# A conditioned two-layer feed-forward kernel: eight LoRA groups written out over three slots of rows, one weight load moved in the load queue, and a one-part convolution for the first tile

## The chip, the cores and the metric

The kernel runs on one core of one Trainium2 chip. The metric is the device time of one execution in microseconds, given as the median of several executions; lower is better.

## The reference

The input is x of 64 x 32 x 512 (batch, head, length; 2048 rows of 512). Layer 0 filters every row with a state-space kernel, written here as a causal convolution, masks it by a length for each batch, and adds a gated feed-forward of it. Layer 1 adds a gated feed-forward of width 1376 whose three matrices each have a LoRA term chosen by the batch's index, and then a quantised 512 x 512 layer with GELU.

```python
# layer 0
dtA = A * dt[:, None]
K   = 2.0 * einsum('hn,hnl->hl', Ct, exp(dtA[:, :, None] * arange(L))).real
y   = irfft(rfft(x, n=2*L) * rfft(K, n=2*L)[None], n=2*L)[..., :L] + x * D[:, None]
y   = y * (arange(L) < length[:, None])[:, None, :]
x1  = x + (silu(y @ w1.T) * (y @ w3.T)) @ w2.T
# layer 1, with the LoRA row of each batch
g   = x1 @ W_gate.T + 0.5 * (x1 @ A_gate[i].T) @ B_gate[i].T
u   = x1 @ W_up.T   + 0.5 * (x1 @ A_up[i].T)   @ B_up[i].T
h   = silu(g) * u
z   = x1 + ... + h @ W_down.T + 0.5 * (h @ A_down[i].T) @ B_down[i].T
# then a normalised, quantised 512 x 512 layer with GELU, added to z
```

## The kernel before

All five engines have a program of their own, in the order in which it is written, and wait on one another by semaphores; there is no planner. Products are made in about fp32 accuracy: every operand is split into a high half (ScalarE rounds it) and a low half (VectorE subtracts), and `mm3` issues three matmuls, high by high, high by low and low by high, at lines 190 to 192. Rows are handled in four tiles of 512 (`NT`), weights in chunks of two 128-wide blocks.

**The first tile.** A tile is 8 heads, convolved in four pairs of heads. TensorE multiplies the pair's Toeplitz rows (`toep_hi`, `toep_lo`) with the input's halves (`conv`, lines 764 and 766): `toep_lo` by the high half goes to part 0 of a PSUM bank, `toep_hi` by both halves at once to parts 0 and 1. So ScalarE copies part 1 out (`conv_part`, line 1177), VectorE adds part 0 to it (line 1729) and multiplies by the length mask (line 1731), ScalarE makes the high half (`conv_high`) and VectorE the low one (`low_half`, line 1719). For the first tile there is other work between on VectorE: low halves of the Toeplitz rows and of the weights. When the four low halves are there, TensorE begins the gate matmuls of chunk 0.

**The LoRA groups.** Between the two layers, x1 (after layer 0) is split by groups of 8 batches (256 rows), and each group is multiplied with its batches' 128 rows of A_gate and A_up. The rows of group g come by DMA from `by_group` into `ar_raw`, which has two slots; ScalarE makes `ar_hi`, VectorE `ar_lo` (`split`, lines 1149 and 1575). TensorE makes the 24 matmuls, VectorE masks the product into `tm` (line 2046), ScalarE makes `t_hi`, VectorE `t_lo` (line 2050), and the x1 rows two groups ahead are split (`x1_high`, `x1_low`; lines 1386 and 2055). Groups 0 and 1 and groups 6 and 7 are written out as `pair(...)`; groups 2 to 5 are a loop with two rounds. VectorE's order for a group is:

```python
split(1 - u, i + u)            # ar_lo of the group after
tm   = t_bank * lmask          # waits for TensorE
t_lo = tm - t_hi               # waits for ScalarE's t_hi
a_lo = x1b - a_hi              # two groups ahead, waits for ScalarE's a_hi
```

Two blocks of gate and up matmuls (`gate_up_main`) stand between the groups on TensorE, to be completed later by the LoRA part (`gate_up_rows`), which needs `b_hi` and `b_lo`, the split rows of B that POOL gathers into `lr_raw` after the last `ar_lo`. `lr_raw` lies over slot 0 of `ar_raw`.

**The load queue.** SP issues nearly all transfers, in its written order. Behind the groups it loads the down-projection's LoRA rows (`ad_raw`; `down_rows(r)` waits for `ad_lo` of the round before), four of them, and then the weights `raw[:, 1]` of the second block of layer 1 (`w1[3]`). The half chunk (one block, four tiles) runs in that time; at its last tile ScalarE and VectorE split `raw[:, 1]` (`next_gate_up`), and then the B rows of the next round (`b_split`).

Of the kernel before, what the change touches and what calls it, by code (L numbers as in the profile page):

```python
# [28 lines left out]
GB = P // RANK  # L29
NG = BATCH // GB  # L30
# [23 lines left out]
def build(nc, x_t, par, d_row, length, idx, w0, sc0, w1, tab_t, tab_l, tab_bd, wq, bias, rowbase, out):  # L54
    with ExitStack() as top:
# [59 lines left out]
        with ExitStack() as hidden_unrounded:  # L115
            scope[0] = hidden_unrounded
            h_f = sb("h_f", [P, 4, TT])
            scope[0] = top
        h_hi = sb("h_hi", [P, 2, TT], F32R)
# [36 lines left out]
        with ExitStack() as same_place:  # L156
            scope[0] = same_place
            ypart = sb("ypart", [P, 2, 2, KB * BATCH])
        scope[0] = top
# [28 lines left out]
        def mm3(pe, out_ap, st_hi, st_lo, mv_hi, mv_lo, start, stop, skip=False):  # L188
# [35 lines left out]
        c_a, c_ah, c_al, c_tp, c_tm, c_th, c_tl = ([sem(f"{n}{i}") for i in range(2)] for n in (  # L224
            "c_a", "c_ah", "c_al", "c_tp", "c_tm", "c_th", "c_tl"))
# [130 lines left out]
        def group_rows(u):  # L356

            return ar_raw[:, u].rearrange("p (b j r) -> p j b r", b=GB, r=RANK)

        def split_rows(t, u):  # L360

            return t[:, u].rearrange("p j (b r) -> p j b r", r=RANK)
# [49 lines left out]
        with nc.Block() as block:  # L412
            @block.sync
            def _(sp):
# [113 lines left out]
                for g in range(2):  # L528
                    projection_rows(g)
# [41 lines left out]
            def _(pool):  # L571
# [102 lines left out]
                for i in range(2):  # L674
                    pool.wait_ge(c_al[i], NG // 2)
# [47 lines left out]
            def _(pe):  # L723
# [17 lines left out]
                def conv(t):  # L741

                    pe.wait_ge(s_xl, t + 1)
                    for q in range(4):
# [10 lines left out]
                        if j >= 2:  # L755
                            pe.wait_ge(s_cadd, j - 1)
# [129 lines left out]
                def pair(i):  # L886
                    for u in range(2):
                        pe.wait_ge(c_al[u], i + 1)
                        past(pe, c_tm[u], i)
                        at = bass.ds(i * (2 * GT) + u * GT, GT)  # L890
                        for w in range(2):
                            for k in range(KB):
                                if w == 0 and k == 0:
                                    pe.wait_ge(s_x1l, 2 * i + (u + 1))
                                last = mm3(pe, t_bank[u][:, w], ar_hi[:, u, w * KB + k], ar_lo[:, u, w * KB + k],
                                           a_hi[:, k, at], a_lo[:, k, at], start=(k == 0), stop=(k == KB - 1), skip=True)
                        last.then_inc(c_tp[u], 1)
# [8 lines left out]
                pair(0)  # L906
                pe.wait_ge(s_wlg[1], NC0 + 1)
                gate_up_main(ps_gu[1], 0, 1, 0)
                with pe.Fori(1, NG // 2 - 1) as i:
                    pair(i)  # L910
                gate_up_main(ps_gu[0], 1, 1, 0)
                pair(NG // 2 - 1)


# [61 lines left out]
                for u in range(2):  # L976
                    pe.wait_ge(c_tm[u], NG // 2)
# [162 lines left out]
            def _(act):  # L1140
# [5 lines left out]
                def split(u, n):  # L1146
                    act.wait_ge(c_a[u], n * 16 + 16)
                    past(act, c_tp[u], n)
                    act.activation(split_rows(ar_hi, u), group_rows(u), ACT.Copy).then_inc(c_ah[u], 1)
# [20 lines left out]
                def conv_part(t, *pairs):  # L1170

                    for q in pairs:
                        j = 4 * t + q
                        act.wait_ge(s_conv, j + 1)
                        if j >= 2:
                            act.wait_ge(s_cadd, j - 1)
# [23 lines left out]
                conv_part(0, 0, 1)  # L1200
                conv_high(0, 0)
                kernel_high(1)
                conv_part(0, 2)
                conv_high(0, 1)
                conv_part(0, 3)
                conv_high(0, 2, 3)
# [92 lines left out]
                def chunk(c, first, last_chunk, second=False):  # L1299
                    for t in range(NT):  # L1300
# [49 lines left out]
                        if last_chunk and t == NT - 1:  # L1350
                            for u in range(2):
                                split(u, 0)
# [21 lines left out]
                act.wait_ge(s_ev, M1)  # L1374

                def pair(i, last_pair):
                    for u in range(2):
                        first = isinstance(i, int) and i == 0
                        if not (last_pair and u or first and not u):
                            split(1 - u, i + u)  # L1380
                        act.wait_ge(c_tm[u], i + 1)
                        act.activation(t_hi[:, :, bass.ds(i * (2 * GT) + u * GT, GT)],
# [6 lines left out]
                with act.Fori(1, NG // 2 - 1) as i:  # L1389
                    pair(i, False)  # L1390
# [1004 lines left out]
```

## Time and profile before

| | |
|---|---|
| median of 3 executions | 1094.37 us (1092.18 to 1095.6) |
| profiled execution | 1093.76 us, span 1092.0 us |
| mean granted clock of TensorE | 0.987 |
| TensorE busy with matmuls | 1018.2 us (93%), 5136 |
| TensorE weight loads | 852.8 us (78%) |
| VectorE | 631.9 us (58%) |
| ScalarE | 344.6 us (32%) |
| POOL | 166.7 us (15%) |

The span goes from the first to the last instruction of the profiled execution. Busy time is the time in which at least one instruction of the engine runs. A granted clock of 1.0 is 2.4 GHz, 0.5 is 1.2 GHz. The profile also lists idle time before instructions, with the work that ended it.

### The profile page before, as it was taken

How to read it: one execution, taken by the hardware profiler on the slowest of the kernel's cores; microseconds unless marked ns; L12 is line 12 of the kernel's file. 1: busy time of each engine (PE TensorE's matmuls, PEld its weight loads, DVE VectorE, ACT ScalarE, POOL GpSimd, SP SyncE). 2: the span in 40 equal slices, each digit the busy share in tenths (PEclk: the TensorE clock that was granted, in tenths of full speed). 3: DMA queues.
4: the chain of work that ended last, by engine and by line, in shares of the span. 5: the costliest groups of instructions: out<-in, count | busy, mean ns of one | idle time of the engine just before them, and what ended most of it. 6: DMA issues, size and time to landing. Idle time of an engine off the chain costs nothing.

```text
span 1092.0 us, 13503 instructions
## 1 busy us (share of the span) xinstructions
PE 1018.2 (93%) x5136; PEld 852.8 (78%) x5136; DVE 631.9 (58%) x811; ACT 344.6 (32%) x553; POOL 166.7 (15%) x220
## 2 busy tenths in 40 slices
PE   0799999999999999999779899999999999999985
PEld 0588888778888888888668688888888888888863
DVE  8876677877646565544764433433433434546787
ACT  1543232333334242311442221321321321224554
POOL 4400104223131310000021001001001001101222
PEclk9899999999999999999999899999999999999998
DMA  3578244354353431120122311211211211121112
GB/s 106 180 254 282 58 142 97 84 137 108 100 120 106 113 89 63 52 84 1 60 87 66 123 34 49 87 40 49 86 38 48 86 38 48 58 67 46 63 59 86
DMA packets 93277, 95.36 MB, mean 87 GB/s; under 512 B 58098, under 2 KB 66482, under 8 KB 93106
## 3 DMA queue, kind: packets, MB, share of 16 engines
q1 hardware_dynamic: 85938, 70.66, 21.6%
q0 software_dynamic: 7296, 24.12, 7.7%
q8 instruction: 27, 0.44, 0.2%
q14 instruction: 16, 0.13, 0.0%
HBM read 77.84 MB, written 16.92 MB: 87 GB/s over the span
## 4 chain that ended last, share of the span: by engine, by line
PE 83%; DVE 9%; issue 2%; ACT 2%; DMA 2%; POOL 0%; DVEq 0%; ACTq 0%; SPq 0%; POOLq 0%
PE ps_g L190 17%; PE ps_g L191 17%; PE ps_g L192 17%; PE ps_d L190 9%; PE ps_d L191 9%; PE ps_d L192 9%; PE ps_g L766 2%; DVE ar_lo L1575 1%; PE ps_g L764 1%; DMA raw<-in_w 1%; PE ps_d L1028 1%; ACT a_both L1386 1%; DVE tmp L1586 1%; PE ps_g L1060 0%; DVE td L2224 0%
## 5 line engine op out<-in xcount | busy, mean ns | idle before, releaser
L190 PE MATMUL ps_g<-a_both,gu_hi 128*128 128x512 f32 x544 | 214.5, 394 | 6.2 <-DVE a_both L1719 3.6
L191 PE MATMUL ps_g<-a_both,gu_hi 128*128 128x512 f32 x544 | 213.3, 392 | 0.0
L192 PE MATMUL ps_g<-a_both,gu_lo 128*128 128x512 f32 x544 | 212.9, 391 | 0.0
L190 PEld LDWEIGHTS ps_g<-a_both,gu_hi 128*128 128x128 f32 x544 | 103.3, 190 | 25.7 <-DVE a_both L1719 3.7
L192 PEld LDWEIGHTS ps_g<-a_both,gu_lo 128*128 128x128 f32 x544 | 102.9, 189 | 22.2
L191 PEld LDWEIGHTS ps_g<-a_both,gu_hi 128*128 128x128 f32 x544 | 103.1, 190 | 18.2
L2073 DVE TENSOR_TENSOR s_act<-s_act,ps_g 128x512 f32<-128x512 f32 x44 | 30.3, 689 | 149.3 <-PE ps_g L192 148.8
L398 POOL DMA_INDIRECT by_batch<-in_tab_t,rows_t x64 | 68.6, 1072 | 209.9 <-DMA by_chunk<-by_batch 200.6
L398 POOL DMA_INDIRECT lr_raw<-in_tab_l,rows x40 | 38.5, 963 | 313.3 <-DVE b_lo L2093 295.5
L1403 ACT ACTIVATE h_hi<-s_act 128x512 fp32r<-128x512 f32 x44 | 27.8, 632 | 151.3 <-DVE s_act L2073 151.3
L1397 ACT ACTIVATE s_act<-ps_g 128x512 f32<-128x512 f32 x43 | 25.8, 600 | 141.0 <-PE ps_g L192 140.9
L190 PE MATMUL ps_d<-dn_hi,h_hi 128*128 128x512 f32 x176 | 69.4, 394 | 0.0
L192 PE MATMUL ps_d<-dn_hi,h_lo 128*128 128x512 f32 x176 | 68.7, 390 | 0.0
L191 PE MATMUL ps_d<-dn_lo,h_hi 128*128 128x512 f32 x176 | 68.6, 390 | 0.0
L190 PE MATMUL ps_d<-h_hi,dn_hi 128*128 128x512 f32 x160 | 63.1, 395 | 0.8 <-DVE h_lo L1926 0.8
L191 PE MATMUL ps_d<-h_lo,dn_hi 128*128 128x512 f32 x160 | 62.4, 390 | 0.0
L192 PE MATMUL ps_d<-h_hi,dn_lo 128*128 128x512 f32 x160 | 62.3, 390 | 0.0
L190 PE MATMUL ps_g<-t_hi,b_hi 128*128 128x256 f32 x176 | 49.7, 283 | 8.3 <-DVE b_lo L2093 4.8
L2150 DVE TENSOR_TENSOR x1b<-x1b,ps_d 128x2048 f32<-128x2048 f32 x16 | 36.6, 2288 | 28.8 <-PE ps_d L192 28.8
L191 PE MATMUL ps_g<-t_lo,b_hi 128*128 128x256 f32 x176 | 50.2, 285 | 0.0
L2077 DVE TENSOR_TENSOR h_lo<-s_act,h_hi 128x512 fp32r<-128x512 f32 x44 | 30.5, 692 | 33.6 <-ACT h_hi L1403 33.6
L192 PE MATMUL ps_g<-t_hi,b_lo 128*128 128x256 f32 x176 | 49.7, 282 | 0.0
(305 smaller groups left out, 2161.9 us busy)
## 6 DMA issues: line engine op xcount, KB each, us to landing
raw<-in_w SPq DMA_DIRECT2D x25, 768.0 KB, 5.9
toep_hi<-krev_hi SPq DMA_DIRECT2D x12, 512.0 KB, 6.4
toep_lo<-krev_lo SPq DMA_DIRECT2D x12, 512.0 KB, 7.5
by_chunk<-by_batch SPq DMA_DIRECT2D x64, 96.0 KB, 2.1
ad_raw<-by_chunk SPq DMA_DIRECT2D x24, 256.0 KB, 3.0
acc<-in_x_t SPq DMA_DIRECT2D x4, 1024.0 KB, 11.0
by_group<-by_batch SPq DMA_DIRECT2D x64, 64.0 KB, 1.6
ar_raw<-by_group SPq DMA_DIRECT2D x8, 512.0 KB, 3.4
```

The source lines that it names most:

```text
L190: pe.matmul(out_ap, st_hi, mv_hi, start=start, stop=False, skip_group_check=skip)
L191: pe.matmul(out_ap, st_hi, mv_lo, start=False, stop=False, skip_group_check=skip)
L192: return pe.matmul(out_ap, st_lo, mv_hi, start=False, stop=stop, skip_group_check=skip)
L398: return pool.indirect_dma_start(out=dst, out_offset=None, in_=table, in_offset=bass.IndirectOffsetOnAxis(ap=group, axis=0))
L764: pe.matmul(bank[:, i, 0, d:KB], toep_lo[:, hh, lags], a_hi4[:, 0:KB - d, h, :], start=(d == 0), stop=False, skip_group_check=True)
L766: last = pe.matmul(bank[:, i, :, d:KB], toep_hi[:, hh, lags], a_both4[:, :, 0:KB - d, h, :], start=False, stop=True, skip_group_check=True)
L1028: last = pe.matmul(ps_d[:, s % 4, k * P:(k + 1) * P], a[:, k, rows_s], ident_r[:], start=(a is a_hi and k == 0), stop=(a is a_lo), skip_gr ...
L1397: act.activation(s_act[:, f], ps_gu[G_BANK[f]], ACT.Silu).then_inc(s_silu[f], 1)
L1403: act.activation(h_hi[:, f], s_act[:, f], ACT.Copy).then_inc(s_hh[f], 1)
L2073: dve.tensor_tensor(s_act[:, f], s_act[:, f], ps_gu[U_BANK[f]], ALU.mult).then_inc(s_mul[f], 1)
L2077: dve.tensor_tensor(h_lo[:, f], s_act[:, f], h_hi[:, f].bitcast(F32), ALU.subtract).then_inc(s_hl[f], 1)
L2150: dve.tensor_tensor(zt, zt, ps_d[:], ALU.add).then_inc(s_ev, 1)
```

## The change

Three edits.

1. First tile: `conv(0)` uses `mm3` into part 0 alone, 24 matmuls a pair with at most 256 columns in place of 16 with at most 512. ScalarE's four copies and VectorE's four adds for that tile go; VectorE masks straight from PSUM.
2. The LoRA groups: the pairs and the loop become eight groups written out. Rows have a third slot (`ar3_raw` in the place of `ypart`, `ar3_hi` and `ar3_lo` in the place of `h_hi` and `h_lo`), and the first three groups' rows are loaded together; ScalarE makes `ar_hi` three groups ahead of the product that it splits. VectorE's order in a group is now product, x1's low half two groups ahead, rows' low half three groups ahead, then `t_lo`. The large add ahead of the groups is cut in two (groups 2 and 3, then 4 to 7), and `projection_low(1)` and `(2)` stand between the adds. The low halves of layer 1's first down weights (`down_low`) move from ahead of group 0's product to groups 5 and 6.
3. SP issues `w1[3]` ahead of the four `down_rows`, and `ad_raw`'s first load no longer waits for the last `t_lo`.

```diff
+ROW_SLOT = (0, 1, 2, 0, 1, 2, 1, 2)
...
                 def projection_rows(g):
-                    if g >= 2:
-                        sp.wait_ge(c_al[g % 2], g // 2)
-                    sp.dma_start(ar_raw[:, g % 2], by_group[g]).then_inc(c_a[g % 2], 16)
+                    older = [v for v in range(g) if ROW_SLOT[v] == ROW_SLOT[g]]
+                    if older:
+                        sp.wait_ge(c_al, older[-1] + 1)
+                    sp.dma_start(raw_rows(g), by_group[g]).then_inc(c_a[ROW_SLOT[g]], 16)
...
-                for g in range(2, NG):
+                for g in range(3, NG):
                     projection_rows(g)
-                sp.wait_ge(c_tl[1], NG // 2)
                 sp.dma_start(ad_raw[:].rearrange("p b f r -> p (b f r)"),
                              by_chunk[0, :, 0:2 * GB * 2 * RANK]).then_inc(r_ad, 16)
-                for r in range(1, NT + 1):
-                    down_rows(r // NT, r, r % NT)
                 sp.wait_ge(s_wlg[1], NC0 + 1)
                 sp.wait_ge(s_wld[1], NC0 + 1)
                 sp.dma_start(raw[:, 1].rearrange("p a n -> p (a n)"), w1[3]).then_inc(s_raw0[1], 16)
+                for r in range(1, NT + 1):
+                    down_rows(r // NT, r, r % NT)
...
-                for i in range(2):
-                    pool.wait_ge(c_al[i], NG // 2)
+                pool.wait_ge(c_al, NG)
...
+                                if t == 0:
+                                    last = mm3(pe, bank[:, i, 0, d:KB], toep_hi[:, hh, lags], toep_lo[:, hh, lags],
+                                               a_hi4[:, 0:KB - d, h, :], a_lo4[:, 0:KB - d, h, :],
+                                               start=(d == 0), stop=True, skip=True)
+                                    continue
...
+                def project(g):
+                    pe.wait_ge(c_al, g + 1)
+                    if g >= 2:
+                        pe.wait_ge(c_tm, g - 1)
+                    pe.wait_ge(s_x1l, g + 1)
...
+                for g in range(NG):
+                    if g == 2:
+                        pe.wait_ge(s_wlg[1], NC0 + 1)
+                        gate_up_main(ps_gu[1], 0, 1, 0)
+                    elif g == NG - 2:
+                        gate_up_main(ps_gu[0], 1, 1, 0)
+                    project(g)
...
+                projection_high(2)
+                act.wait_ge(s_evk, 3)
+                x1_high(2)
+                for g in range(NG):
+                    if g + 3 < NG:
+                        projection_high(g + 3)
+                    act.wait_ge(c_tm, g + 1)
+                    act.activation(t_hi[:, :, g * GT:(g + 1) * GT], tm[:, g % 2].rearrange("p (a n) -> p a n", a=2),
+                                   ACT.Copy).then_inc(c_th, 1)
+                    if g + 3 < NG:
+                        if g == 1:
+                            act.wait_ge(s_ev, M1)
+                        x1_high(g + 3)
...
+                    y = ytmp[:, q % 2]
+                    if t:
+                        dve.wait_ge(s_cpart, j - 3)
+                        dve.tensor_tensor(y, ypart[:, q % 2], conv_bank[q % 2][:, :, 0], ALU.add).then_inc(s_cadd, 1)
+                        dve.wait_ge(s_cadd, j - 3)
+                    else:
+                        dve.wait_ge(s_conv, j + 1)
+                    dve.tensor_tensor(y, y if t else conv_bank[q % 2][:, :, 0], bc(cmask[:].rearrange("p k b -> p (k b)"), 1, 2),
                                       ALU.mult).then_inc(s_cmul, 1)
...
-                            for b, n in ((0, GB), (GB, GB), (2 * GB, BATCH - 2 * GB)):
+                            for b, n in ((0, GB), (GB, GB), (2 * GB, 2 * GB), (4 * GB, BATCH - 4 * GB)):
...
                                 if b == GB:
+                                    projection_low(1)
                                     x1_low(0)
-                            x1_low(1)
+                                elif b == 2 * GB:
+                                    projection_low(2)
+                                    x1_low(1)
...
+                for g in range(NG):
+                    dve.wait_ge(c_tp, g + 1)
+                    if g >= 2:
+                        dve.wait_ge(c_tl, g - 1)
+                    dve.tensor_tensor(tm[:, g % 2].rearrange("p (a n) -> p a n", a=2), t_bank[g % 2],
+                                      bc(lmask[:], 1, 2), ALU.mult).then_inc(c_tm, 1)
+                    if g + 2 < NG:
+                        x1_low(g + 2)
+                        if g + 3 < NG:
+                            projection_low(g + 3)
+                        else:
+                            down_low(0, NC0 - 1)
+                    elif g + 2 == NG:
+                        down_low(1, NC0 - 1)
+                    dve.wait_ge(c_th, g + 1)
+                    at = slice(g * GT, (g + 1) * GT)
+                    dve.tensor_tensor(t_lo[:, :, at], tm[:, g % 2].rearrange("p (a n) -> p a n", a=2),
+                                      t_hi[:, :, at].bitcast(F32), ALU.subtract).then_inc(c_tl, 1)
```

`projection_high(g)` and `projection_low(g)` are the former `split` on ScalarE and VectorE with the slot of group g; `projection_high(g)` waits for project(g - 3).

## Rows read from the trace of the kernel before

**Rows 1.** TensorE's waits, whole span: waiter, releaser, total us, times, longest

```profile
PE ps_g L190 <- DVE ar_lo L1575: 5.2, 3, 1.9
PE ps_g L190 <- DVE b_lo L2093: 4.8, 1, 4.8
...
PE ps_g L190 <- DVE a_both L1719: 3.6, 1, 3.6
PE ps_g L190 <- DVE b_lo L2112: 3.5, 1, 3.5
...
PE ps_g L190 <- ACT s_act L1437: 1.9, 1, 1.9
```

**Rows 2.** Windows: length; PE, PEld, DVE, ACT, POOL busy; PEclk, DMA share, GB/s

```profile
34.00:36.60 2.60, 2.37 (x16) 2.17 (x16) 2.60 (x3) 1.71 (x3) 0.00 (x0) 1.00 1.05 403
...
39.30:42.50 3.20, 1.11 (x19) 0.57 (x18) 2.99 (x5) 1.80 (x4) 2.81 (x6) 1.00 0.00 0
42.50:45.50 3.00, 2.91 (x16) 2.78 (x17) 2.96 (x5) 0.00 (x0) 2.47 (x7) 0.75 0.06 11
...
52.30:58.00 5.70, 5.70 (x14) 4.50 (x15) 5.40 (x10) 1.66 (x2) 0.00 (x0) 0.53 1.04 360
```

**Rows 3.** VectorE's groups from 34 to 52.3 us: busy us, mean ns, idle before

```profile
L1729 DVE TENSOR_TENSOR ytmp<-ypart,ps_g 128x512 f32<-128x512 f32 x4 | 2.7, 678 | 0.3 <-ACT ypart L1177 0.2
```

**Rows 4.** TensorE's timeline in the LoRA groups: start us, us, line, operation

```profile
530.38 0.36 PE L190 MATMUL ps_g<-a_both,ar_hi 128*128 128x256 f32 x1 [3.43 <-DVE a_both L1747]
...
549.89 0.38 PE L190 MATMUL ps_g<-a_both,ar_hi 128*128 x1 [1.88 <-DVE ar_lo L1575]
...
554.82 0.38 PE L190 MATMUL ps_g<-a_both,ar_hi 128*128 x1 [1.82 <-DVE ar_lo L1575]
...
562.03 0.28 PE L190 MATMUL ps_g<-a_both,ar_hi 128*128 128x256 f32 x1
...
567.52 0.28 PE L192 MATMUL ps_g<-a_both,ar_lo 128*128 128x256 f32 x1
```

**Rows 5.** VectorE's groups from 526.9 to 575 us, columns as in rows 3

```profile
L1575 DVE TENSOR_TENSOR ar_lo<-ar_raw,ar_hi 128x1024 fp32r<-128x1024 f32 x7 | 8.5, 1218 | 0.0
L2046 DVE TENSOR_TENSOR tm<-ps_g,lmask 128x512 f32<-128x512 f32 x8 | 5.5, 684 | 1.3 <-PE ps_g L192 1.3
L2055 DVE TENSOR_TENSOR a_both<-x1b,a_both x4 | 4.9, 1225 | 1.5 <-ACT a_both L1386 1.5
L1974 DVE TENSOR_TENSOR x1b<-acc,ps_d 128x1536 f32<-128x1536 f32 x1 | 3.0, 2986 | 0.0
L2050 DVE TENSOR_TENSOR t_lo<-tm,t_hi 128x512 f32 x4 | 2.8, 693 | 3.7 <-ACT t_hi L1382 3.7
```

**Rows 6.** All engines' waits, 515 to 575 us, columns as in rows 1

```profile
ACT b_hi L1430 <- DMA lr_raw<-in_tab_l,rows_h: 3.7, 2, 3.2
```

**Rows 7.** POOL's timeline, its first gather of B rows

```profile
565.23 0.95 POOL L398 DMA_INDIRECT lr_raw<-in_tab_l,rows_h  x1 [173.66 <-DVE ar_lo L1575]
```

**Rows 8.** Transfers, us to landing: page; issues at 565, 569, 609 us

```profile
ar_raw<-by_group SPq DMA_DIRECT2D x8, 512.0 KB, 3.4
...
lr_raw<-in_tab_l,rows_h POOLq DMA_INDIRECT x1, 2.9
...
lr_raw<-in_tab_l,rows_h POOLq DMA_INDIRECT x1, 4.2
...
raw<-in_w SPq DMA_DIRECT2D x1, 768.0 KB, 7.1
```

**Rows 9.** SP's timeline, the load of the second block's weights

```profile
609.02 0.38 SPq L543 DMA_DIRECT2D raw<-in_w  x1
```

**Rows 10.** TensorE's timeline around the wait for `b_lo`

```profile
612.11 0.40 PE L190 MATMUL ps_g<-a_both,gu_hi 128*128 128x512 f32 x1
...
614.61 0.39 PE L192 MATMUL ps_g<-a_both,gu_lo 128*128 128x512 f32 x1
...
630.25 0.40 PE L190 MATMUL ps_d<-dn_hi,h_hi 128*128 128x512 f32 x1
```

More of the change, by code:

```diff
@@ L527, in _ @@
                 sp.wait_ge(s_d[1], M1 - NT)
-                for g in range(2):
+                for g in range(3):
                     projection_rows(g)
@@ L883, in _ @@
                 chunk(NC0 - 1, False, True)
[L886 to L897, printed above, removed]
+                def project(g):
[3 more added lines that the diff above has]
+                    pe.wait_ge(s_x1l, g + 1)
+                    hi, lo, at = rows_high(g), rows_low(g), slice(g * GT, (g + 1) * GT)
+                    for w in range(2):
+                        for k in range(KB):
+                            last = mm3(pe, t_bank[g % 2][:, w], hi[:, w * KB + k], lo[:, w * KB + k],
+                                       a_hi[:, k, at], a_lo[:, k, at], start=(k == 0), stop=(k == KB - 1), skip=True)
+                    last.then_inc(c_tp, 1)
                 def gate_up_main(bank, w, f, t):
@@ L974, in half_up @@
                     gate_up(ps_gu[0], 1, 1, t % 2, t, t + 1).then_inc(s_u[1], 1)
-                for u in range(2):
-                    pe.wait_ge(c_tm[u], NG // 2)
+                pe.wait_ge(c_tm, NG)
                 pe.sem_inc(q_td, 1)
@@ L1144, in _, with projection_high @@
                 act.activation(trig_small[1], turns[:], ACT.Sin, scale=TWO_PI / 2).then_inc(s_sin, 1)
[L1146 to L1149, printed above, removed]
+                def projection_high(g):
+                    slot = ROW_SLOT[g]
+                    act.wait_ge(c_a[slot], 16 * ROW_SLOT[0:g + 1].count(slot))
+                    if g >= 3:
+                        act.wait_ge(c_tp, g - 2)
+                    act.activation(of_indices(rows_high(g)), of_batches(raw_rows(g)), ACT.Copy).then_inc(c_ah, 1)
                 def sines(t):
@@ L1350, in chunk @@
                         if last_chunk and t == NT - 1:
-                            for u in range(2):
-                                split(u, 0)
+                            for g in range(2):
+                                projection_high(g)
                         if t == NT - 1:
@@ L1373, in _ @@
                     x1_high(g)
[L1374 to L1382, printed above, removed]
-                                       tm[:, u].rearrange("p (a n) -> p a n", a=2), ACT.Copy).then_inc(c_th[u], 1)
-                        if not last_pair:
-                            at = bass.ds(i * (2 * GT) + (2 + u) * GT, GT)
-                            act.activation(a_hi[:, :, at], x1b[:, :, at], ACT.Copy).then_inc(s_x1h, 1)
-                pair(0, False)
-                with act.Fori(1, NG // 2 - 1) as i:
-                    pair(i, False)
-                pair(NG // 2 - 1, True)
+                projection_high(2)
[11 more added lines that the diff above has]
+                        x1_high(g + 3)
                 def gate(f, m):
@@ L1965, in chunk @@
                         if last_chunk and t == NT - 1:
-                            for u in range(2):
-                                split(u, 0)
+                            projection_low(0)
                         dve.wait_ge(s_d[1], m + 1)
@@ L1982, in chunk @@
                             dve.tensor_tensor(x_tile(acc, t), x_tile(acc, t), ps_d[:], ALU.add).then_inc(s_ev, 1)
-                        if t == NT - 1:
+                        if t == NT - 1 and not last_chunk:
                             for f in range(2):
-                                dve.wait_ge(s_whd[f], c + 2)
-                                dve.tensor_tensor(dn_lo[:, f], raw[:, f, 2], dn_hi[:, f].bitcast(F32),
-                                                  ALU.subtract).then_inc(s_wld[f], 1)
+                                down_low(f, c)
                         if second and t == 1:
```

93 lines of the change are left out of this document (38 added, 55 removed).

## The prediction

> **What bounds the kernel now.** I read four views, in this order. First, TensorE's waits over the whole execution [rows 1]. TensorE is busy 1018 of 1092 us, so what other engines do can only be worth what stands in this list. The reader should see that the largest waits near the three edits are few: one before the first gate matmul (3.6 us), those around the LoRA projections (5.2, 3.5 and 1.9), and a single one of 4.8 on `b_lo`. Second, windows over the first 58 us [rows 2] with VectorE's groups there [rows 3]: VectorE has no hole in the first convolutions, and the granted clock is 0.75 and then 0.53, where 0.5 is 1.2 GHz and 1.0 is 2.4 GHz. Third, TensorE's own timeline through the eight LoRA groups [rows 4] with VectorE's groups [rows 5]. Fourth, the transfers that end the two later stalls [rows 6 to 9], and TensorE around the second one [rows 10].
>
> **Part 1: the first tile's convolution.** Each of its four pairs is now written as ScalarE copying the low part out, VectorE adding the two parts, and VectorE masking. The change drops four copies on ScalarE and four adds on VectorE, 4 x 0.678 = 2.7 us [rows 3]. VectorE works without a hole from 34 us until TensorE starts the gate matmuls at 52.3 [rows 2], so this is on the path. In return TensorE does 24 matmuls of at most 256 columns a pair in place of 16, which took 2.37 us [rows 2]. At 0.117 us each (47 steps from 562.03 to 567.52 make 5.49 us [rows 4]) that is 23 x 0.117 + 0.28 = 2.97 us, 0.6 more a pair.
>
> Does TensorE then set the end? I replay VectorE's list with its own durations, in pitches some 0.08 under them because neighbours overlap. The first mask starts at 39.5. A mask (0.62) and a low half of the Toeplitz rows (1.24, both by their shapes in [rows 5]) end at 41.4, and pair 2 runs on TensorE from 41.5 to 44.5. A second mask and the last low half end at 43.3, so pair 3 is bound by TensorE: 44.3 to 47.2. VectorE passes its remaining work (a low half of rows, a 16-partition one, the gate weights' low half, a mask, a low half) by 46.7 and waits 0.5. Then mask (47.9), low half (48.5), ScalarE's last high half and the last low half (49.4), and TensorE starts at 49.45 in place of 52.30: **2.85 us**. Bounds: 3.4 if pair 3 does not hold VectorE up. At the other end nothing: if pairs 2 and 3 run at the low clock, as they partly do now (0.75 [rows 2]), pair 3 ends near 50 us and the gate starts where it starts now.
>
> The gate matmuls then begin at the low clock: 14 in 5.70 us at 0.53 [rows 2], where 14 at full clock take 14 x 0.2275 = 3.2 (0.2275 is the step in 612.11 to 614.61, 11 steps of 2.50 us [rows 10]). That loses 2.5 us. Before it TensorE idles 3.6 us; after the change 2.25 us, and its hole between pairs 1 and 2 shrinks as well. Whether the stretch comes back no row decides; bounds 0 and 2.5, and I take half, **1.25 us**.
>
> The Trainium skill, TensorE: Matmul & The Clock Gate, Part 1, says the low clock is the default state and activity releases it. By that rule alone, with TensorE busier ahead of 52 us, the whole 2.5 would come back and the sum below would be 1.25 us larger.
>
> **Part 2: the eight groups.** A group now costs 554.82 - 549.89 = 4.93 us [rows 4], while its 24 matmuls take 24 x 0.117 = 2.8. VectorE has four operations a group: 0.68 + 1.22 + 1.22 + 0.69 = 3.8 [rows 5], 3.5 in pitches. The rest of the 4.93 is VectorE waiting inside its order: for `t_hi`, 3.7 us over four, and for `a_hi`, 1.5 over four [rows 5], 1.3 a group. The new order puts `x1_low(g+2)` and `projection_low(g+3)` between the product's mask and `t_lo(g)`, so both waits are covered by that work, and the third slot lets ScalarE prepare `projection_high(g+3)` ahead. The two `down_low` move out from ahead of group 0's mask to groups 5 and 6, where VectorE has slack.
>
> Replay. Group 0 still starts near 530.4: `projection_low(1)` now stands behind the first two adds, but `x1_low(0)` has to wait for ScalarE's high half there anyway. Then VectorE: the 1536-element add of 2.99 [rows 5], split as 1.0 and 1.95 us, with `projection_low(2)` and `x1_low(1)` (1.14 each) between, ends at 535.4. Five groups of 3.5 end at 552.9, and `tm(5)` with `x1_low(7)` at 554.7. TensorE: project(5) waits for `x1_low(5)` at 547.7, then runs without a wait: project(5) 2.82, the gate block 2.75, project(6) and (7) 2.82 each, to 559.05. Now it ends near 567.8 [rows 4]: **8.7 us**. One part of this is clock: from 554.82 to 562.03 [rows 4] stand 24 small and 12 large matmuls, 5.5 us at full clock, in 7.2. These 1.7 us I count as returned, because the hole in every group ahead of them is gone.
>
> Behind project(7) stands VectorE's `tm`, ScalarE's `t_hi` and `b_hi`, VectorE's `b_lo`. Of the present 3.5 us [rows 1] 0.5 is the gather of `lr_raw` landing late, and 3.2 more is the second gather's landing [rows 6], which delays ScalarE's silu and so TensorE (1.9 [rows 1]). POOL starts its gathers at 565.23, released by the last `ar_lo` [rows 7], 2.6 us ahead of TensorE's end; `projection_low(7)` now ends at 552.3, so they start near 553, 6 us ahead of it, and both landings are in time. Gain 0.5 + 1.9 = **2.4 us**, 11.1 for the part. ScalarE has one operation a group fewer than VectorE, on the same tiles, and isn't the bound. The rows of groups 6 and 7, asked for at 541.9 and 545.4 and 3.4 us on the way [rows 8], arrive when ScalarE reaches them or up to 1 us later, which VectorE's queue covers. For the loop written out I count nothing: no row shows TensorE losing time to it.
>
> **Part 3: the weight load ahead of the down rows.** SP now issues `raw[:, 1]` at 609.02, behind four waits for `ad_lo` [rows 9]; it lands 7.1 us later [rows 8], at 616.1, and ScalarE's and VectorE's splits of it hold back `b_lo`, for which TensorE waits 4.8 us [rows 1]. Then TensorE runs at the low clock. From 614.84 to 630.25 [rows 10] pass 15.4 us, and at full clock the work is 24 small and 24 large: 24 x 0.117 + 24 x 0.2275 = 8.3. So 4.98 of waiting and 2.1 of clock are to be had. After the change the load is issued when `down_low(1)` is done, 557.7, and lands by 565; ScalarE's split then follows its `ad_hi` at once (in the times of before 607.7 to 608.8, then `b_hi` to 609.8), `b_lo` ends at 611.3 and TensorE needs it at 614.84. **7.1 us** with 3.5 us to spare. What is late next: `dn_lo`, at 615.1, needed at 623.1. Behind the waiting load in SP's queue stand the down rows, first needed at 566; the cover is 8 us.
>
> The early load can meet POOL's last gather of the second pair (issued 557.4). A gather alone lands in 2.9 us, beside a 256 KB transfer in 4.2 [rows 8]. ScalarE reaches it 2 us after a lone one would land (562.3 against 560.3), so 4.2 costs nothing, which I take; the bound for 768 KB, three times the excess of 1.3, is 2.9 + 3.9 = 6.8, landing at 564.2, which costs 2 us.
>
> The Trainium skill, DMA: Bandwidth & Descriptors, Queues, rings and completion order, says each DMA engine takes turns between the queues that have work, a packet at a time. By that a gather beside the load takes at most about twice its 2.9 us, 5.8, which an estimate from that rule puts at 1 us lost: the sum would be that much smaller.
>
> **Sum.** 2.85 + 1.25 + 11.1 + 7.1 = 22.3 us off the profiled execution's 1093.76: 1071.5. That execution is 0.6 under the median, so I forecast **1072 us**.
>
> **The rivals.**
> *A, the convolution gives nothing.* Pairs 2 and 3 at the low clock, and the gate still starting in it: 2.85 + 1.25 lost, 1076. For it: the clock is low there now. Against: the hole ahead of them (from 39.3 to 42.5 TensorE is busy 1.1 of 3.2 us [rows 2]) shrinks to 0.6.
> *B, the groups end on another wait.* TensorE drops to the low clock after its 3 us hole at 559 (2.1 us, as in part 3) or the gather is held up by the load (2 us): 1074 to 1076. Against: the hole that stands there now, 3.5 us on `b_lo` [rows 1], is longer.
> *C, the weight load does not do what it says.* If `raw[:, 1]` was not what `b_lo` waited behind, the 7.1 stay: 1079. Against: [rows 8, 9] put its landing at 616.1, and `b_lo` ends three operations later, at 619.7.
> *D, the clock comes back whole.* TensorE, busier from 34 to 49 us, starts the gate matmuls at full clock: 1.25 us more, 1070.7. For it: the stretch at 0.75 ahead of it follows a hole of 2 us [rows 2] that goes. Against: a hole of 2.25 us stays right ahead of the gate. The rule of the Trainium skill named in part 1 (TensorE: Matmul & The Clock Gate) speaks for it.
> *E, slower.* Rows for groups 6 and 7 are requested only when an older slot's low half is done, and if a landing takes longer than VectorE's cover of about 1 us, every us comes out of TensorE. To eat 22 us, both must take some 15 us where they take 3.4 now. Nothing else is on the queues at 545 us; this is hardly possible.
>
> **How the numbers follow.** Forecast as it stands, 1071 to 1075: 0.44. D, 1068.5 to 1071: 0.22. A 0.13, B 0.12, C 0.04, no change 0.03, E 0.02. The range leaves out C and the two last, and some of A and B: low end 1072 - 1.25 (clock back whole) - 0.55 (pair 3 not bound) - 1.3 (measurement) = about 1069, and 1068 for what replays miss; high end A with a part of B, 1078. Within 0.3% is about what a measurement of this kernel can tell from no change; 22 us is 2%. So faster 0.95, same 0.03, slower 0.02.
>
> **What would show it.** Right: first gate matmul near 49.5; no ScalarE copies of the low part for tile 0; group distance 3.5; the project blocks over near 559; no wait on `b_lo` of the size 4.8, and ScalarE's `gu_hi` not waiting for `raw`. Wrong: a new wait on `ar_lo` in groups 6 and 7, granted clock under 0.8 at 44 to 47 us or 557 to 565 us, or `lr_raw` landing after 562.4.

## The result, and the profile after

The changed kernel takes 1077.66 us (median of 4 runs, 1076.29 to 1079.45), the kernel before 1094.98 in the same comparison (4 runs, 1092.18 to 1096.08). The ratio is 0.9847, with a 95% interval of 0.9822 to 0.9871: 17.3 us faster, where 22.3 were forecast. The profiled execution took 1077.73 us, 16.0 less than the profiled one of before.

First TensorE's waits over the whole span of the changed kernel (waiter, releaser, total us, times, longest), against [rows 1]:

```profile
PE ps_g L1086 <- DVE td L2250: 4.7, 2, 3.7
...
PE ps_g L199 <- DVE b_lo L2138: 2.9, 1, 2.9
PE ps_g L199 <- DVE s_four L1867: 2.4, 1, 2.4
PE ps_g L199 <- DVE a_both L1734: 2.3, 1, 2.3
PE ps_g L791 <- ACT s_act L1331: 2.2, 1, 2.2
```

The waits on `ar_lo` (5.2) and the single one of 4.8 on `b_lo` are gone, and the one ahead of the first gate matmul fell from 3.6 to 2.3. One is new: 2.2 us at L791, the start of the second tile's convolution, on ScalarE's silu. The chain that ended last says who is behind it (start us, us, what):

```profile
59.38 0.30 DVE S L1598
...
60.08 0.32 DVE Fm L1686
60.40 0.61 DVE s_act L1953
61.03 0.63 ACT h_hi L1335
61.66 0.49 ACT s_act L1331
...
62.29 0.36 PE ps_g L791
```

VectorE works through angles, tables and low halves without a hole from 46.9 us and comes to the first tile's product `s_act` at 60.4. ScalarE's `h_hi` waits for that, and in ScalarE's order the second silu stands behind `h_hi`. TensorE, done at 60.1, waits for the silu.

Now the LoRA groups. TensorE's timeline (start us, us, line, operation, idle before), and SP's issue of the weight load:

```profile
526.70 0.36 PE L199 MATMUL ps_g<-a_both,ar_hi 128*128 128x256 f32 x1 [3.42 <-DVE a_both L1766]
...
555.20 0.28 PE L201 MATMUL ps_g<-a_both,ar_lo 128*128 128x256 f32 x1
558.36 0.39 PE L199 MATMUL ps_g<-t_hi,b_hi 128*128 128x256 f32 x1 [2.89 <-DVE b_lo L2138]
```

```profile
554.08 0.33 SPq L562 DMA_DIRECT2D raw<-in_w  x1
```

And VectorE's own timeline, three masks of the groups:

```profile
535.02 0.68 DVE L2074 TENSOR_TENSOR tm<-ps_g,lmask 128x512 f32<-128x512 f32 x1
...
538.57 0.69 DVE L2074 TENSOR_TENSOR tm<-ps_g,lmask 128x512 f32<-128x512 f32 x1
...
542.05 0.68 DVE L2074 TENSOR_TENSOR tm<-ps_g,lmask 128x512 f32<-128x512 f32 x1
```

The groups come 3.5 us apart (538.57 - 535.02, 542.05 - 538.57), where 4.93 stood in [rows 4], and TensorE's eight blocks with the two large ones take 28.8 us in place of 37.4. The load goes out at 554, 55 us ahead of [rows 9].

Last, windows of the changed kernel (length; busy us and instructions of PE, PEld, DVE, ACT, POOL; granted clock, DMA share, GB/s):

```profile
48.40:55.00 6.60, 6.56 (x29) 5.45 (x30) 6.29 (x11) 2.18 (x3) 1.01 (x5) 1.00 1.03 365
...
526.70:555.50 28.80, 28.66 (x216) 27.26 (x216) 27.29 (x31) 15.46 (x19) 5.85 (x4) 1.00 0.32 99
...
559.00:562.40 3.40, 3.40 (x14) 3.01 (x14) 1.54 (x3) 1.83 (x4) 2.60 (x3) 0.50 0.25 77
...
1040.00:1047.70 7.70, 5.78 (x36) 3.77 (x36) 5.74 (x8) 2.63 (x4) 0.00 (x0) 1.00 0.09 34
1047.70:1051.40 3.70, 0.05 (x1) 0.00 (x0) 3.67 (x4) 2.86 (x9) 0.00 (x0) 0.88 0.00 0
1051.40:1067.50 16.10, 16.04 (x66) 11.35 (x67) 9.95 (x20) 6.77 (x10) 4.48 (x4) 0.50 0.18 66
```

The same stretches of the end in the kernel before, whose code there is the same:

```profile
1068.40:1072.10 3.70, 0.05 (x1) 0.00 (x0) 3.67 (x4) 2.86 (x9) 0.00 (x0) 0.90 0.00 0
1072.10:1085.20 13.10, 11.24 (x72) 7.09 (x72) 11.12 (x21) 7.47 (x12) 5.03 (x4) 0.90 0.21 80
```

Here the missing gain shows. The gate matmuls, at 0.53 in [rows 2], run at 1.00; but behind the 2.9 us hole at 555 the clock is at 0.50, and behind the 3.7 us hole at 1048 it stays at 0.50 for 16 us, with TensorE busy throughout. Both kernels have that second hole, equally long. From it to TensorE's end pass 17.6 us (1051.46 to 1069.03), and 13.0 in the kernel before, where the clock came back.

To place the gain in time, the table compares starts of the same instruction: how many us each profiled execution is ahead of the first profile of the kernel before. The marks are the first convolution matmul (a, at 34.2 us in the kernel before), the last add of layer 0 (b, 530.2; in the changed kernel the first of the two that it is cut into), two products on VectorE (c, 606.1 and d, 630.5), a late add of `td` (e, 1033.6) and the end (f, 1092.0). Marks c and d, first in the kernel before, then in the changed one:

```profile
606.14 0.69 DVE L2073 TENSOR_TENSOR s_act<-s_act,ps_g 128x512 f32<-128x512 f32 x1 [1.25 <-PE ps_g L192]
...
630.45 0.69 DVE L2073 TENSOR_TENSOR s_act<-s_act,ps_g 128x512 f32<-128x512 f32 x1 [4.62 <-PE ps_g L192]
```

```profile
592.57 0.69 DVE L2099 TENSOR_TENSOR s_act<-s_act,ps_g 128x512 f32<-128x512 f32 x1 [1.25 <-PE ps_g L201]
...
609.74 0.69 DVE L2099 TENSOR_TENSOR s_act<-s_act,ps_g 128x512 f32<-128x512 f32 x1 [4.04 <-PE ps_g L201]
```

In the table, the last column is where the granted clock was low ahead of TensorE's end; labels in brackets are the runs of the next section.

| execution | a | b | c | d | e | f | low clock, us |
|---|---|---|---|---|---|---|---|
| before, first | 0 | 0 | 0 | 0 | 0 | 0 | 44-47, 51-58, 556-559, 617-624, 1071-1075 |
| before, second (e9) | 0.24 | 0.20 | 0.47 | 0.58 | 0.57 | 0.58 | the same |
| changed, first | 0.88 | 3.68 | 13.57 | 20.71 | 20.66 | 16.16 | 559-562, 1050-1068 |
| changed, second (e5) | 0.16 | 1.38 | 11.25 | 18.38 | 18.38 | 18.44 | 49-53, 223-227, 561-565, 1053-1056 |
| changed, third (e10) | 0.32 | 3.16 | 9.45 | 16.59 | 16.52 | 16.52 | 49-52, 526-533, 561-567, 1055-1059 |
| five holes filled (e6) | 0.69 | 3.39 | 14.28 | 21.42 | 21.42 | 21.48 | none |
| five holes filled (e11) | -0.08 | 2.63 | 13.75 | 20.88 | 20.84 | 17.01 | 1028-1038 |
| and silus first (e7) | 0.23 | 5.30 | 16.25 | 23.38 | 23.36 | 23.38 | none |
| and more holes (e13) | 0.08 | 5.08 | 16.26 | 23.40 | 23.35 | 23.39 | none |

### The profile page after: what moved, and what is told of

It is laid out like the page before. It is cut to its first block, busy times and chain, and to the rows that moved or that the text cites. A ratio compares the mean times of both kernels' runs of the same rounds, so it can differ in the third digit from the quotient of the medians.

```text
span 1075.9 us, 13466 instructions
## 1 busy us (share of the span) xinstructions
PE 1019.2 (95%) x5168; PEld 854.8 (79%) x5168; DVE 627.7 (58%) x808; ACT 342.9 (32%) x549; POOL 172.9 (16%) x220
## 4 chain that ended last, share of the span: by engine, by line
PE 89%; DVE 8%; issue 1%; ACT 1%; DMA 0%; DVEq 0%
PE ps_g L199 18%; PE ps_g L200 18%; PE ps_g L201 18%; PE ps_d L199 10%; PE ps_d L200 10%; PE ps_d L201 10%; PE ps_g L793 2%; PE ps_d L1054 1%; PE ps_g L1086 1%; PE ps_g L791 1%; DVE theta L1598 1%; DVE tmp L1601 1%; DVE acc L2201 0%; DVE a_both L1698 0%; PE ps_g L1071 0%
```

## The experiments

Two theories stood after the first profile. T: the terms for the work hold, and the rest is lost to low stretches of TensorE's clock that follow its holes. Its rival: one of the three parts gave less than forecast, or the end is bound by VectorE or by transfers. In all kernels the extra matmuls go into PSUM banks that nothing reads at that time, so what is computed stays the same.

**The hole of the tail, filled.** In the changed kernel (e1) and in the kernel before (e2):

```diff
                 for s in range(8, 12):
                     product(s)
+                    if s == 9:
+                        for k in range(14):
+                            pe.matmul(ps_gu[1], q_t(2)[:, 0, k % KB * P:(k % KB + 1) * P], w_q[:, k % KB],
+                                      start=True, stop=True)
```

> The changed kernel with 14 extra matmuls (128x512, into a bank that nothing reads at that time) put into TensorE's 3.7 us hole between the 10th and the 11th product of the third block of outputs, some 25 us ahead of the end. Theory T, the tail's clock: the changed kernel was 20.7 us ahead until this hole and lost 4.6 us behind it, because the clock fell to half in the hole and stayed there for 17 us (3.4 us in the kernel before). Filled, the granted clock stays at 1.0 to TensorE's end, the 17.6 us from the hole to TensorE's end become 12 to 13, and the time falls by 4.5 to 5.5 us to about 1072.5. Rival R, the tail is set by VectorE or transfers and the clock does not matter: within 1 us of the changed kernel's 1077.7.

> The kernel before with the same 14 extra matmuls in the same hole. T: its own low stretch there is only 3.4 us and costs 1.3 us (eight matmuls in 3.17 where 1.90 is full clock), part of which its next wait on VectorE (1.8 us) covers: 0 to 1.3 us less than the kernel before, 1093 to 1095. Then the difference to the changed kernel with the fill is 20 to 22 us. R: the same as the kernel before, and the difference stays 17.

Measured: e1 1076.54 us (ratio 0.9831, 0.9801 to 0.9861), e2 1094.81 (1.0004, 0.9986 to 1.0023). The windows of e1 around the filled hole, behind it, and at 224 us:

```profile
1050.50:1054.40 3.90, 3.23 (x15) 1.29 (x14) 3.87 (x4) 2.86 (x9) 0.00 (x0) 1.00 0.00 0
1054.40:1067.40 13.00, 10.21 (x71) 6.68 (x72) 11.05 (x21) 7.43 (x12) 5.00 (x4) 1.00 0.22 82
...
224.10:227.50 3.40, 3.40 (x9) 2.66 (x10) 3.40 (x4) 1.70 (x3) 0.86 (x1) 0.50 0.57 122
```

The tail did what T said: clock 1.00, and 13.0 us where 17.6 stood. The total did not: 1.1 us less, not 4.5 to 5.5. (e2 came out as expected, so the difference between the two was 18.3 us, not 20 to 22.) In the profiled execution of e1 the clock fell elsewhere, among others behind the 2.4 us hole at 222 us (the wait on `s_four`), which the first profile passed at 1.00. That made a second theory, T2: the holes are always there, and which of them is followed by a low stretch differs between executions.

**One part alone**, each on the kernel before with the tail filled: e3 takes over the first tile's convolution, e4 the place of the load, e8 the groups with the three slots. The diff of e4, without the filled tail:

```diff
-                for r in range(1, NT + 1):
-                    down_rows(r // NT, r, r % NT)
                 sp.wait_ge(s_wlg[1], NC0 + 1)
                 sp.wait_ge(s_wld[1], NC0 + 1)
                 sp.dma_start(raw[:, 1].rearrange("p a n -> p (a n)"), w1[3]).then_inc(s_raw0[1], 16)
+                for r in range(1, NT + 1):
+                    down_rows(r // NT, r, r % NT)
```

> The kernel before with the fill and part 1 alone (first tile's convolution in one part). The prediction's term is 4.1 us (2.85 of VectorE's list and 1.25 of clock). What the traces suggest: 2.9 us, as the clock that comes back at the gate matmuls is lost again in a wait on ScalarE's silu that VectorE's list sets; so 2.9 us under the kernel before with the fill, and TensorE's wait ahead of the second tile's convolution grows from nothing to about 2.2 us. If the clock counted too: 4 to 5.4 us.

> The kernel before with the fill and part 3 alone (the weight load issued ahead of the down rows). The prediction's term is 7.1 us: the wait of 4.8 us on the low half of the rows goes, and the clock behind it stays at 1.0 (2.1 us). If only the wait goes and the low clock stays: 5.0. Rival: the load was not what was waited for: 0.

> The kernel before with the tail filled and part 2 alone (the eight LoRA groups). The prediction's term is 11.1 us. What the first profile of the changed kernel suggests: from the end of layer 0 to the second output chunk's activations 9.9 (10.5 by 560 us, and 0.6 lost by 572 to a low stretch behind the 2.9 us hole). Rival: the loop written out costs something, or the third slot's rows come late: under 8.

Measured: e3 1090.76 us (0.9957, 0.9937 to 0.9978), e4 1089.34 (0.9945, 0.9925 to 0.9966), e8 1084.68 (0.9910, 0.9895 to 0.9925). Against e2's 1094.81 these are 4.1, 5.5 and 10.1 us, each with an uncertainty of some 2 us. Positions in the traces are sharper. In e3 the second tile's convolution starts 2.72 us earlier, counted from the first one's start: the 2.9 expected from the trace. The wait ahead of it, expected with 2.2 us, did not show: the gate matmuls ran at the low clock from 49 to 56 us, TensorE ended them later, and the start came at the same time as in the changed kernel. Since the clock did not come back in e3, e3 by itself does not test the clock term of part 1; e14 below does. In e4 the lead grows by 7.13 us from c (-2.41) to d (4.72), the prediction's term; but the control e2 gains 1.51 there itself, since in it only 3.4 us of low clock followed the hole, not 6.8. So 5.6 us are the part's own against e2. In e8 the lead grows by 9.8 us from b to c, as expected (9.9).

**The changed kernel again, and its holes filled.** e5 is the changed kernel unedited. In e6 five holes are filled; two of the five places:

```diff
                 conv(0)
+                pe.wait_ge(s_whg[0], 1)
+                for k in range(16):
+                    pe.matmul(ps_d[:, 0, 2 * P:], gu_hi[:, 0, 0, 0], gu_hi[:, 0, 0].rearrange("p k n -> p (k n)")[:, 0:256], start=True, stop=True, skip_group_check=True)
                 chunk(0, True, False)
...
+                pe.wait_ge(s_ev, M1)
+                for k in range(10):
+                    pe.matmul(ps_d[:, 0], gu_hi[:, 0, 0, 0], gu_hi[:, 0, 0].rearrange("p k n -> p (k n)")[:, 0:512], start=True, stop=True, skip_group_check=True)
                 pe.wait_ge(c_tm, NG)
```

> The changed kernel once more, unedited, for a second profile and more times. Theory T2: the work is the same in every execution, and the low stretches of the clock come behind TensorE's holes in some executions and not in others (the kernel with the tail filled had one behind the 2.4 us hole at 222 us, which the first profile of the changed kernel passed at full clock). So the granted clock is low in other places than in the first profile, each 3.4 us of low clock on a busy TensorE costs about 1.6 us, and the time stays between 1072 and 1080. Rival: the 17 us of low clock in the tail belong to the changed kernel; then they are there again, and the end is again 16 us ahead of the kernel before where TensorE at 1010 us is 20.7 ahead.

> The changed kernel with extra matmuls into banks that nothing uses at that time in five holes of TensorE: 16 of 256 columns ahead of the first gate matmul (2.3 us), 8 of 512 in the first block of seven products (2.4), 13 ahead of the first LoRA group (3.4), 10 ahead of the first LoRA rows (2.9), 14 in the tail (3.7). T2: no low stretch is left but the last, when TensorE has ended; the time is the changed kernel's work at full clock, 1072 to 1074, and its spread shrinks. Rival: the low stretches have nothing to do with the holes, or cost nothing: 1076 to 1078 as without.

Measured: e5 1077.11 us (0.9853, 0.9834 to 0.9872; 1075.41 to 1081.87), e6 1074.44 (0.9818, 0.9803 to 0.9832; 1072.28 to 1077.11). Windows of e5, each hole and what follows it:

```profile
46.80:49.10 2.30, 0.04 (x1) 0.00 (x0) 2.03 (x4) 1.40 (x2) 1.92 (x5) 1.00 0.99 285
49.40:52.80 3.40, 3.40 (x9) 2.63 (x9) 3.20 (x6) 1.35 (x2) 0.72 (x5) 0.50 1.03 345
...
221.10:223.50 2.40, 0.04 (x2) 0.01 (x1) 2.37 (x4) 0.83 (x3) 0.00 (x0) 1.00 1.04 341
223.50:226.90 3.40, 3.40 (x8) 2.72 (x9) 3.40 (x4) 1.65 (x3) 0.76 (x1) 0.50 0.61 139
```

and of e6 over the same places:

```profile
46.30:60.20 13.90, 13.40 (x65) 10.65 (x64) 13.14 (x26) 5.58 (x6) 2.92 (x9) 1.00 1.02 362
...
219.00:224.00 5.00, 4.49 (x20) 3.35 (x19) 4.93 (x6) 2.60 (x4) 0.00 (x0) 1.00 0.98 318
521.00:530.00 9.00, 8.46 (x49) 7.07 (x47) 8.26 (x10) 6.49 (x8) 0.00 (x0) 1.00 0.44 122
553.00:562.00 9.00, 8.15 (x52) 6.98 (x52) 5.35 (x8) 3.68 (x8) 4.81 (x6) 1.00 0.48 146
1043.00:1067.00 24.00, 17.43 (x104) 10.27 (x102) 19.84 (x28) 12.01 (x24) 6.28 (x5) 1.00 0.17 66
```

e5's low stretches stand at other places than the first profile's, and its tail cost no more than the kernel before's (18.38 to 18.44 in the table). The rival for e5, 17 us of low clock in the tail as the changed kernel's own, falls. e6 has no low stretch and is 21.5 us ahead of the kernel before, by its profile (1072.28 against 1093.76). Its median of 1074.44 is above the 1072 to 1074 that T2 gave, and its spread of 4.8 us is hardly less than the 6.5 of e5: something was left.

**Further profiles of the unedited kernels (e9, e10), of e6 (e11) and of e7 (e12),** the kernel that is described below:

> A second profile of the kernel before, unedited. T2: the same holes of TensorE as in the first profile, to 0.1 us apart from the start, but low stretches of the clock behind another choice of them; time 1090 to 1099. Rival: the low stretches belong to the kernel and stand where they stood (44, 51 to 58, 556, 617 to 624, 1071).

> A third profile of the changed kernel, unedited. T2: low stretches behind some of its holes at 46, 221, 523, 555 and 1048 us, again another choice; time 1072 to 1080, and a clock that is low at 49 to 53 us costs nothing by the start of the second tile's convolution. Rival: low stretches in the same places as in one of the first two profiles.

> A second profile of the changed kernel with extra matmuls in five holes. T2: again no low stretch ahead of TensorE's end; time 1071 to 1075. Rival: the first profile had none by chance, and one or more come back.

> A second profile of the changed kernel with extra matmuls in five holes and the two silus first. T2: no low stretch ahead of TensorE's end; no wait ahead of the second tile's convolution; time 1069 to 1073. Rival: low stretches come back.

Measured, one run each: e9 1093.21 us, e10 1077.33, e11 1076.76, e12 1070.05. e9 was a miss for T2: the kernel before had its low stretches where it had them in the first profile, to 0.3 us. (In e2, the same kernel but for the filled tail, one stood at 576 us, which neither profile of the kernel before has, and 617 to 624 was only half as long.) e10 went as T2 said, though three of its four low stretches stand where e5 has one. e12 went as expected. e11 was a miss that told what was left:

```profile
1027.80:1028.80 1.00, 0.01 (x1) 0.04 (x2) 1.00 (x3) 0.98 (x3) 0.00 (x0) 0.61 0.05 21
1028.80:1038.30 9.50, 9.50 (x31) 7.10 (x32) 7.11 (x12) 6.02 (x9) 3.73 (x3) 0.50 0.30 111
```

There is a hole of only 1.0 us, not filled, and behind it TensorE is busy for 9.5 us at 0.50; 3.9 us were lost (20.84 to 16.95 by the next add of `td`).

**More holes filled (e13)**, on the kernel of e7: three more of the tail's holes, of 1.0, 1.4 and 1.0 us, and the last one of 1.8. The first of the four:

```diff
                     if t == 3:
+                        pe.wait_ge(e_qt, 4)
+                        for k in range(4):
+                            pe.matmul(ps_gu[1], q_t(1)[:, 0, k * P:(k + 1) * P], w_q[:, k], start=True, stop=True)
                         product(4 * t - 6)
```

> The kernel with five holes filled and the two silus first, and four more, smaller holes of the tail filled as well (4 matmuls ahead of one product of the third block, 5 and 4 ahead of the third block's transposes and the last LoRA rows, 7 ahead of the last two products). T2: a hole of 1.0 us was followed by 10.2 us of low clock in the second look at the kernel with five holes filled, and cost 3.9 us; with these filled too no low stretch is left in any execution, and the median falls by 0.5 to 2 us under the kernel with the silus first, to 1070 to 1072, and its spread shrinks. Rival: holes of about 1 us matter too seldom: within 0.5 us of it, about 1072.

Measured: 1070.21 us (0.9777, 0.9750 to 0.9804), five runs from 1070.13 to 1070.37, beside 1091.61 to 1099.97 of the kernel before on the same chip. With these holes gone too the spread is 0.24 us, where e7 had 5.0 (1069.73 to 1074.71) and the kernel before 8.4. Its median is the lowest of all versions. Its interval overlaps that of e7 (0.9777 to 0.9811), so what the last four holes gain is not clear of the noise; that the spread shrank is.

**VectorE's list behind the first convolution (e7)**: the kernel of e6 with the first tile's two silus ahead of the first `h_hi` on ScalarE, and its two products ahead of the first `h_lo` on VectorE:

```diff
-                            act.wait_ge(s_g[f], m + 1)
-                            if not (first and t == 0):
-                                act.wait_ge(s_hl[f], m)
-                            act.activation(s_act[:, f], ps_gu[G_BANK[f]], ACT.Silu).then_inc(s_silu[f], 1)
+                            for e in ((0, 1), ())[f] if first and t == 0 else (f,):
+                                act.wait_ge(s_g[e], m + 1)
+                                if not (first and t == 0):
+                                    act.wait_ge(s_hl[e], m)
+                                act.activation(s_act[:, e], ps_gu[G_BANK[e]], ACT.Silu).then_inc(s_silu[e], 1)
```

> The same with the first tile's two silus ahead of the first high half on ScalarE, and its two products ahead of the first low half on VectorE. Theory V: VectorE's unbroken list from 48 to 61 us, through ScalarE's order, sets the start of the second tile's convolution, so that what the clock gives back at the gate matmuls is lost in a wait of 2.2 us; then the wait goes and 1.5 to 2.2 us are gained over the kernel with the holes filled. Rival: another wait takes its place at once (the bank that the second pair's convolution writes): under 0.5 us.

Measured: 1072.44 us (0.9794, 0.9777 to 0.9811), 2.0 under e6. The wait at L791 is in e6,

```profile
PE ps_g L791 <- ACT s_act L1350: 2.2, 1, 2.2
```

and gone in e7, where TensorE waits from 30 to 70 us only 1.4 us for the Toeplitz rows of the first convolution and 0.3 ahead of the gate; at b its lead is 5.30 - 0.23 = 5.07 where e6 has 2.70. So V holds: VectorE's list, through ScalarE's order, set that start.

**Parts undone, with the five holes filled:** e14 is e6 without part 1, e15 is e6 without part 3 (the diff of e4 backwards).

> The changed kernel with five holes filled, with part 1 undone (first tile's convolution in two parts again). By the prediction's step for VectorE's list part 1 is worth 2.85 us; by its clock term 1.25 more. T2 with V: 2.7 to 2.9 us later by the start of the second tile's convolution and 2.7 to 2.9 us slower at the end, about 1075, unless a low stretch comes behind its longer hole of 3.6 us. Rival: 4 us and more.

> The changed kernel with five holes filled, with part 3 undone (the weight load behind the down rows again). The prediction's term is 7.1 us, 5.0 of waiting and 2.1 of clock. T2: the wait on the low half of the rows is back with 3.3 to 4.8 us, and a low stretch behind it costs up to 3.4 us more; so 5 to 7.1 us slower, 1077 to 1079. Rival: under 4 us, as the load then meets less traffic.

Measured, one run each: e14 1074.86 us, 2.6 behind the profiled execution of e6 (1072.28), as expected. It has a low stretch from 43 to 47 us, in the first convolution, where the kernel before has one too. But its gate matmuls run at 1.00, where [rows 2] has 0.53, and TensorE then waits for the silu:

```profile
51.60:58.00 6.40, 6.39 (x28) 5.31 (x29) 6.10 (x11) 2.26 (x3) 0.00 (x0) 1.00 1.02 374
```

```profile
PE ps_g L784 <- ACT s_act L1347: 2.2, 1, 2.2
```

Its second tile's convolution starts 31.69 us behind the first one's, in the kernel before 31.71. So with the convolution in two parts as well, the clock at the gate matmuls gave 0.02 us at the next meeting point.

e15 took 1090.52, far outside of what was expected, and for the most part not because of part 3: behind TensorE's hole ahead of the first convolution the clock fell for 27 us.

```profile
32.90:34.80 1.90, 0.00 (x0) 0.00 (x0) 1.33 (x2) 1.62 (x3) 0.00 (x0) 1.00 1.05 406
35.20:47.00 11.80, 11.80 (x67) 10.81 (x66) 8.63 (x14) 4.26 (x7) 6.71 (x17) 0.50 0.25 94
47.00:62.50 15.50, 15.50 (x69) 15.11 (x70) 8.16 (x13) 4.35 (x6) 0.17 (x2) 0.50 0.79 266
```

That costs about 10 us (its lead is -7.3 at b, e11's 2.6). The 16 extra matmuls ahead of the gate lie in this stretch and ran at 0.50 themselves; the clock came back behind them, at 62.5 us. Part 3 can still be read in e15 from c to d: 1.02 gained there, against 7.14 in e6, so 6.1 us, with a hole of 4.3 and one low stretch behind it.

## Why the prediction was right in its parts and wrong in its sum

The time, 1077.7, lies inside the range (1068 to 1078) by 0.3 us, 5.7 us above the forecast. That it is inside is luck: the range's high end was made from rival A and a part of B, and A did not happen. The terms, in us, from the table's marks (part 1 from a to b, part 2 from b to c, part 3 from c to d):

| term | forecast | first profile | at full clock (e6) |
|---|---|---|---|
| start (jitter ahead of the change) | 0 | 0.88 | 0.69 |
| part 1 | 2.85 + 1.25 | 2.80 | 2.70 |
| part 2 | 11.1 | 9.89 | 10.89 |
| part 3 | 7.1 | 7.14 | 7.14 |
| d to the end | 0 | -4.55 | 0.06 |
| sum | 22.3 | 16.16 | 21.48 |

Without the jitter the last sum is 20.8, 1.5 under the forecast, and 1.4 of that is part 1.

**Part 1, VectorE's list: right.** The first gate matmul came 3.86 us earlier, 0.88 of it start jitter: 2.98, forecast 2.85. **Its clock term: wrong, 0 and not 1.25.** The stretch at 0.53 came back whole in the first profile (rival D), and nothing came of it. From the first to the second tile's convolution the gain is 2.76 us with the gate matmuls at 1.00 (first profile), and 2.76 each time with a low stretch there (e5, e10, e1); in e14 a gate at 1.00 gave 0.02. VectorE's list, through ScalarE's order, sets the second tile's start (e7); a faster TensorE only waits longer ahead of it. The step failed because it asked whether the clock comes back, and not which engine ends last behind it.

**Part 2: right.** Group distance 3.5 as forecast; eight blocks in 28.8 us, forecast 28.65. Of the gathers, ScalarE waited 1.2 us for the second one's landing, at no cost to TensorE, whose wait of 1.9 in [rows 1] is gone. At full clock the part gives 10.9. The 1.0 lost in the first profile is the low stretch at 559 behind the hole of 2.9 us: rival B's clock, priced at 2.1, to which I gave 0.12 together with the gather. All three profiles of the changed kernel have it, and it is one of the signs of being wrong that the prediction named.

**Part 3: right.** The 4.8 us wait went, the load cost TensorE nothing by way of the gathers, and 7.14 us came. Between 5.6 and 7.1 it depends on how much low clock follows the hole in the kernel that it is compared with.

**The sum: this is the step that failed.** It took back 5 us of low clock of the kernel before (1.25, 1.7 and 2.1) and put in none, as though low stretches went with the holes that the change removes. Two of these three terms came (parts 2 and 3 at full clock), the 1.25 did not. The larger error is the term for low stretches in the changed kernel, which the sum put at nothing: it keeps holes of 2 to 4 us, at 46 and 555 us somewhat shorter than before, at 221, 523 and 1048 us as they were. Low stretches came behind some of them in each execution: 1.0 us at 559 and 4.6 in the tail in the first profile, 1.6 at 223 and 1.0 at 561 in the second (e5), none in the first profile of e6, where the holes are filled. With these and the smaller ones of the tail filled (e13) the time hardly scatters. That part of the loss is shown. Why an execution has its low stretch behind one hole and not another, and why the kernel before had them twice in the same places, stays open.

The Trainium skill, TensorE: Matmul & The Clock Gate, Part 1, says that the low clock is the default state and activity releases it. Where holes were filled the traces agree: with extra matmuls alone, e6's first profile has no low stretch. In the tail of the first profile they do not: TensorE is busy 16.04 of 16.10 us at 0.50, and in e15 for 27 us, so busy time by the profile did not bring the clock back there.

## What to carry to other kernels

Keep the clock out of the sum: work out the gain at full clock, and add the low stretches apart, as a spread over all holes that the kernel keeps, not only those that the change removes. Where a kernel's times scatter by several us, look at the granted clock behind TensorE's holes, here down to one of 1.0 us, and try filling them with matmuls into an unused bank: here five filled holes gave 2.7 us (1077.11 to 1074.44), four more 2.2 (1072.44 to 1070.21, a difference within the spread of e7), and the spread fell to 0.24. Before counting a faster engine as a gain, find which engine's list ends last at the next meeting point.

## What the runs showed of the hardware

A hole of 1.0 us was followed by 10 us at half clock (e11), while behind the hole of 3.7 us in the tail the low clock lasted 3.4 us in four profiles (both of the kernel before, e5, e10) and 17 in one. A busy TensorE did not by itself bring the clock back: it stayed at 0.50 with TensorE over 99% busy for 16 us (transposes and products of the end) and for 27 us in e15 (the small matmuls of the first convolution, 16 extra ones and the first gate matmuls). And a low stretch was free where TensorE would have waited for VectorE's list next: at 49 us it cost nothing in three executions (e1, e5, e10).
